# Last layer's score as a rank-two product, its value product in plain float32, and the next group's rows turned beside the score

### Which function is being tuned?

```python
h = jnp.maximum(_layernorm(x, axis=-1), 0.0)
Wh = jnp.einsum('bnf,fo->bno', h, W)              # W: 256 x 256
s1 = Wh @ a1                                      # one number a node
s2 = Wh @ a2
e = s1[:, :, None] + s2[:, None, :]               # 64 x 64 a graph
e = jnp.where(e >= 0, e, 0.2 * e)
e = jnp.where(adj_matrix[None] == 0, -jnp.inf, e)
attention = jax.nn.softmax(e, axis=-1)
x = x + jnp.einsum('bij,bjo->bio', attention, Wh)
```

### What was edited?

The score's two sums are now rows. Six products of 512 columns (`rank_rows`), whose weights are zero but for two columns, put s1 into row 0 and s2 into row 32 of `pS`. ScalarE copies row 0 into `own`, VectorE row 32 into `other`; the opposite rows of these two tiles hold ones, and the rest zeros, set once by GpSimd. The score is then the mask product and one plain float32 product a tile, `own` by `other`. Between the rows and the score TensorE does half of the projection and the turning of the next group's rows. The values and the turned probabilities stay in plain float32, one product a tile instead of three, and VectorE's two lo halves of them are gone. The halves of the turned rows and the reciprocals of the sums get a second buffer. ScalarE takes the next group's hi halves ahead of the exponential; VectorE takes their lo halves ahead of the sum, and the residual sum of group g + 2 at the head of step g, where that of group g + 3 stood at the end.

```diff
-        wa_hi, wa_lo = sb("e_wa_hi", [P, KD, 2, P], F32R), sb("e_wa_lo", [P, KD, 2, P], F32R)
+        wa_hi, wa_lo = sb("e_wa_hi", [P, KD, P], F32R), sb("e_wa_lo", [P, KD, P], F32R)
+        S1, S2 = 0, 32
...
+        hT_hi, hT_lo = ([sb(f"e_hT{n}{b}", [P, KD, GROWS], F32R) for b in range(2)] for n in ("hi", "lo"))
+        v = [sb(f"e_v{b}", [P, GT, D]) for b in range(2)]
         e = sb("e_e", [P, GT, NODES])
-        top, total, inv = sb("e_top", [P, GT]), sb("e_total", [P, GT]), sb("e_inv", [P, GT])
+        top, total, inv = sb("e_top", [P, GT]), sb("e_total", [P, GT]), [sb(f"e_inv{b}", [P, GT]) for b in range(2)]
         prob = sb("e_prob", [P, GT, P])
...
+        probT = sb("e_probT", [P, GT, P])
         pT = ps("e_pT", [P, KD, GROWS])
...
+                nc.gpsimd.memset(f32(wa_hi[:, :, :]), 0.0).then_inc(sem["cleared"], 1)
+                nc.gpsimd.memset(f32(wa_lo[:, :, :]), 0.0).then_inc(sem["cleared"], 1)
+                nc.gpsimd.memset(own[:, :], 0.0).then_inc(sem["cleared"], 1)
+                nc.gpsimd.memset(other[:, :], 0.0).then_inc(sem["cleared"], 1)
+                pool.wait_ge(sem["cleared"], 4)
+                nc.gpsimd.memset(own[S2:S2 + 1, :], 1.0).then_inc(sem["cleared"], 1)
+                nc.gpsimd.memset(other[S1:S1 + 1, :], 1.0).then_inc(sem["cleared"], 1)
+                pool.wait_ge(sem["cleared"], 6)
...
+                def rank_rows(g, b):
+
+                    hi, lo = hT_hi[b % 2], hT_lo[b % 2]
                     pe.wait_ge(sem["h_lo"], g + 1)
                     pe.wait_ge(sem["h_hi"], g + 1)
                     wait(pe, sem["e_done"], 2 * g)
                     flat = pS[:, :, :].rearrange("p t r -> p (t r)")
-                    nc.tensor.matmul(flat, ident_r[:, :], mask[:, :, :].rearrange("p t r -> p (t r)"), start=True, stop=False)
                     for k in range(KD):
-                        mm3(nc, flat, wa_hi[:, k, 1, :], wa_lo[:, k, 1, :], hT_hi[:, k, :], hT_lo[:, k, :], False, False)
+                        last = mm3(nc, flat, wa_hi[:, k, :], wa_lo[:, k, :], hi[:, k, :], lo[:, k, :], k == 0, k == KD - 1)
+                    last.then_inc(sem["rank_mm"], 1)
...
+                def score(g):
+
+                    if isinstance(g, int) and g == 0:
+                        pe.wait_ge(sem["cleared"], 6)
+                    pe.wait_ge(sem["own_done"], g + 1)
+                    pe.wait_ge(sem["other_done"], g + 1)
+                    nc.tensor.matmul(pS[:, :, :].rearrange("p t r -> p (t r)"), ident_r[:, :],
+                                     mask[:, :, :].rearrange("p t r -> p (t r)"), start=True, stop=False)
                     for t in range(GT):
                         c = slice(t * P, (t + 1) * P)
-                        for k in range(KD):
-                            last = mm3(nc, pS[:, t, :], hT_hi[:, k, c], hT_lo[:, k, c], wa_hi[:, k, 0, :], wa_lo[:, k, 0, :],
-                                       False, t == GT - 1 and k == KD - 1)
+                        last = nc.tensor.matmul(pS[:, t, :], own[:, c], other[:, c], start=False, stop=t == GT - 1)
                     last.then_inc(sem["s_mm"], 1)
...
+                def project(g, b, tiles):
+                    hi, lo = hT_hi[b % 2], hT_lo[b % 2]
+                    wait(pe, sem["v_done"], g)
+                    for t in tiles:
                         c = slice(t * P, (t + 1) * P)
                         for k in range(KD):
-                            last = mm3(nc, pW[:, t, :], hT_hi[:, k, c], hT_lo[:, k, c], w_hi[:, k, :], w_lo[:, k, :],
+                            last = mm3(nc, pW[:, t, :], hi[:, k, c], lo[:, k, c], w_hi[:, k, :], w_lo[:, k, :],
                                        k == 0, k == KD - 1)
-                    last.then_inc(sem["w_mm"], 1)
+                    if GT - 1 in tiles:
+                        last.then_inc(sem["w_mm"], 1)
...
                 def attend(g, b):
-                    pe.wait_ge(sem["v_lo_done"], g + 1)
-                    pe.wait_ge(sem["p_hi_done"], g + 1)
-                    pe.wait_ge(sem["p_lo_done"], g + 1)
+                    pe.wait_ge(sem["v_done"], g + 1)
+                    pe.wait_ge(sem["p_done"], g + 1)
                     wait(pe, sem["out_done"], g)
                     for t in range(GT):
-                        last = mm3(nc, pO[:, t, :], p_hi[:, t, :], p_lo[:, t, :], v_hi[b % 2][:, t, :], v_lo[b % 2][:, t, :],
-                                   True, True)
+                        last = nc.tensor.matmul(pO[:, t, :], probT[:, t, :], v[b % 2][:, t, :], start=True, stop=True)
                     last.then_inc(sem["o_mm"], 1)
...
                 def step(g, b):
-                    score(g)
-                    project(g)
+                    rank_rows(g, b)
+                    project(g, b, range(GT // 2))
                     if exists(g + 1):
                         turn(g + 1)
+                    score(g)
+                    project(g, b, range(GT // 2, GT))
                     if exists(g - 1):
                         attend(g - 1, b - 1)
-                    turn_prob(g)
                     if exists(g + 3):
                         rows(g + 3)
+                    turn_prob(g)
...
                 def step(g, b):
+                    act.wait_ge(sem["rank_mm"], g + 1)
+                    if isinstance(g, int) and g == 0:
+                        act.wait_ge(sem["cleared"], 6)
+                    nc.scalar.activation(own[S1:S1 + 1, :], pS[S1:S1 + 1, :, :].rearrange("p t r -> p (t r)"), ACT.Copy)\
+                        .then_inc(sem["own_done"], 1)
                     if exists(g + 3):
                         second_norm(g + 3)
                     act.wait_ge(sem["s_mm"], g + 1)
                     wait(act, sem["exp_done"], 2 * g)
                     for r in blocks:
                         nc.scalar.activation(e[r, :, :], pS[r, :, r], ACT.Copy).then_inc(sem["e_done"], 1)
+                    if exists(g + 1):
+                        relu(g + 1, b + 1)
                     act.wait_ge(sem["soft"], SOFT * g + 3)
                     wait(act, sem["t3"], g)
                     for r in blocks:
                         nc.scalar.activation(prob[r, :, r], e[r, :, :], ACT.Exp).then_inc(sem["exp_done"], 1)
                     act.wait_ge(sem["w_mm"], g + 1)
                     wait(act, sem["o_mm"], g - 1)
-                    nc.scalar.activation(v_hi[b % 2][:, :, :], pW[:, :, :], ACT.Copy).then_inc(sem["v_hi_done"], 1)
-                    if exists(g + 1):
-                        relu(g + 1)
-                    act.wait_ge(sem["t3"], g + 1)
-                    nc.scalar.activation(p_hi[:, :, :], pP[:, :, :], ACT.Copy).then_inc(sem["p_hi_done"], 1)
+                    nc.scalar.activation(v[b % 2][:, :, :], pW[:, :, :], ACT.Copy).then_inc(sem["v_done"], 1)
                     if exists(g + 2):
                         normalise(g + 2, b + 2)
+                    act.wait_ge(sem["t3"], g + 1)
+                    nc.scalar.activation(probT[:, :, :], pP[:, :, :], ACT.Copy).then_inc(sem["p_done"], 1)
...
+                    dve.wait_ge(sem["cleared"], 6)
+                    pair = slice(S1, 2 * S2, S2)
+                    for full, hi, lo in ((wa[:, :, :], wa_hi[:, :, pair], wa_lo[:, :, pair]),
+                                         (w_raw[:, :, :], w_hi[:, :, :], w_lo[:, :, :])):
                         link(V.tensor_copy(hi, full))
                         link(V.tensor_tensor(lo, full, f32(hi), ALU.subtract))
...

                 def add_x(g, b):

-                    rows = x3[b % NX]
                     dve.wait_ge(landed[b % 2], 8 * (g - b % 2) + 16)
                     dve.wait_ge(sem["t1"], g + 1)
-                    V.tensor_tensor(rows, pTr, xt[b % 2], ALU.add).then_inc(sem["x3_done"], 1)
+                    wait(dve, sem["out_done"], g - 3)
...
                         dve.wait_ge(sem["soft"], SOFT * g + n[0])

                     if exists(g + 2):
-                        offset(g + 2)
+                        add_x(g + 2, b + 2)
+                    dve.wait_ge(sem["own_done"], g + 1)
+                    V.tensor_copy(other[S2:S2 + 1, :], pS[S2:S2 + 1, :, :].rearrange("p t r -> p (t r)"))\
+                        .then_inc(sem["other_done"], 1)
+                    if exists(g + 2):
+                        measure(g + 2, b + 2)
                     dve.wait_ge(sem["e_done"], 2 * g + 2)
                     link(V.scalar_tensor_tensor(out=e[:, :, :], in0=e[:, :, :], scalar=LEAK, in1=e[:, :, :],
                                                 op0=ALU.mult, op1=ALU.max))
                     link(V.tensor_reduce(top[:, :], e[:, :, :], AX.X, ALU.max))
                     link(V.tensor_tensor(e[:, :, :], e[:, :, :], top[:, :].unsqueeze(2).to_broadcast([P, GT, NODES]), ALU.subtract))
-                    dve.wait_ge(sem["v_hi_done"], g + 1)
-                    V.tensor_tensor(v_lo[b % 2][:, :, :], pW[:, :, :], f32(v_hi[b % 2][:, :, :]), ALU.subtract)\
```

(98 more changed lines are left out.)

### Where does the old version spend its time?

How to read it: one execution, slowest core, us unless ns; L and a number is a source line. 1 busy time by engine, 2 the same in 40 slices (tenths; PEclk the granted TensorE clock), 3 DMA queues, 4 the chain that set the end, 5 groups by cost and what they waited for, 6 DMA issues and landing times. The chain is left out here.

```text
span 2276.4 us, 34367 instructions
## 1 busy us (share of the span) xinstructions
PE 2016.7 (89%) x12664; PEld 1663.1 (73%) x12664; DVE 1287.5 (57%) x2689; ACT 972.1 (43%) x1641; POOL 218.6 (10%) x197
## 2 busy tenths in 40 slices
PE   7998999999999999999927998989886886957887
PEld 6997888888999998888814575665645765747777
DVE  6554664444555555454355665657445776765776
ACT  2544653333343333232204636445341445635553
POOL 1100000000100010101114301101000110000000
PEclk9999999999999999999958999999997998978999
DMA  3201000000000000010042223132203110011221
GB/s 107 75 0 38 0 37 0 0 0 37 1 0 0 0 0 1 1 74 0 0 152 74 84 68 111 57 129 77 91 14 115 55 55 1 0 39 56 75 75 64
DMA packets 83585, 100.38 MB, mean 44 GB/s; under 512 B 9248, under 2 KB 75552, under 8 KB 81184
## 3 DMA queue, kind: packets, MB, share of 16 engines
q1 hardware_dynamic: 83488, 99.07, 13.1%
HBM read 62.16 MB, written 33.55 MB: 42 GB/s over the span
## 5 line engine op out<-in xcount | busy, mean ns | idle before, releaser
L535 ACT ACTIVATE b_gate<-b_pG,b_bias 128x512 f32<-128x512 f32 (+1 forms) x504 | 304.1, 633 | 365.6 <-PE b_pG L51 364.9
L49 PE MATMUL b_pG<-b_xshi,b_whi 128*128 128x512 f32 (+1 forms) x1008 | 367.6, 365 | 6.1 <-DVE b_xslo L584 5.9
L50 PE MATMUL b_pG<-b_xslo,b_whi 128*128 128x512 f32 (+1 forms) x1008 | 367.1, 364 | 0.0
L51 PE MATMUL b_pG<-b_xshi,b_wlo 128*128 128x512 f32 (+1 forms) x1008 | 367.0, 364 | 0.0
L580 DVE CAST b_xshi<-HT 128x512 fp32r<-128x512 f32 (+3 forms) x144 | 59.7, 456 | 274.8 <-PE b_pG L51 274.6
L49 PEld LDWEIGHTS b_pG<-b_xshi,b_whi 128*128 128x128 f32 x1008 | 189.9, 188 | 33.2 <-DVE b_xslo L584 6.1
L50 PEld LDWEIGHTS b_pG<-b_xslo,b_whi 128*128 128x128 f32 x1008 | 189.8, 188 | 25.7
L51 PEld LDWEIGHTS b_pG<-b_xshi,b_wlo 128*128 128x128 f32 x1008 | 189.8, 188 | 25.7
L49 PE MATMUL b_pG<-b_hshi,b_whi 128*128 128x512 f32 (+1 forms) x576 | 205.1, 356 | 0.0
L51 PE MATMUL b_pG<-b_hshi,b_wlo 128*128 128x512 f32 (+1 forms) x576 | 205.1, 356 | 0.0
L50 PE MATMUL b_pG<-b_hslo,b_whi 128*128 128x512 f32 (+1 forms) x576 | 205.1, 356 | 0.0
(11 more groups left out here) (348 smaller groups left out, 4186.8 us busy)
## 6 DMA issues: line engine op xcount, KB each, us to landing
a_xt<-in_x SPq DMA_DIRECT2D x16, 512.0 KB, 5.6
h_scratch<-HT SPq DMA_DIRECT2D x4, 2048.0 KB, 9.0
c_xt<-in_x SPq DMA_DIRECT2D x16, 512.0 KB, 3.8
c_hst<-h_scratch SPq DMA_DIRECT2D x16, 512.0 KB, 5.0
x_scratch<-c_xt SPq DMA_DIRECT2D x16, 512.0 KB, 3.0
c_x<-x_scratch SPq DMA_DIRECT2D x32, 256.0 KB, 4.0
x_scratch<-c_x SPq DMA_DIRECT2D x32, 256.0 KB, 2.1
d_xt<-x_scratch SPq DMA_DIRECT2D x16, 512.0 KB, 3.7
```

Of the source, the lines that this page charges most:

```text
L49: nc.tensor.matmul(out, w_hi, x_hi, start=first, stop=False)
L50: nc.tensor.matmul(out, w_hi, x_lo, start=False, stop=False)
L51: return nc.tensor.matmul(out, w_lo, x_hi, start=False, stop=last)
L535: nc.scalar.activation(gate[s][:, g, 0:plan.n], pG[s][:, g, 0:plan.n], SIG[g], bias=bias[:, plan.p - 1, 2 * g + s:2 * g + s + 1])\
```

### What were the times without the change?

| | |
|---|---|
| profiled execution | 2278.18 us |
| its span in the trace | 2276.4 us |
| TensorE busy, whole span | 2016.7 us (89%) |
| VectorE busy | 1287.5 us (57%) |
| ScalarE busy | 972.1 us (43%) |
| GpSimd busy | 218.6 us (10%) |
| 2000 to 2050 us: TensorE busy, granted clock | 22.50 us, 0.72 |
| 2050 to 2100 us | 39.59 us, 0.84 |
| 2100 to 2150 us | 41.67 us, 0.99 |
| 2150 to 2200 us | 42.75 us, 1.00 |
| 2200 to 2250 us | 43.15 us, 0.93 |

### What happened to the run time?

The edit saved 2.2% of the run time.

The changed kernel takes 2232.27 us (median of four runs, 2230.07 to 2232.98) against 2280.95 us of the kernel before (2276.26 to 2288.2) on the same chip. The ratio is 0.9777, with a 95% interval of 0.9762 to 0.9793: 48.7 us less, or 2.2%. The span of the profiled execution falls from 2276.4 to 2230.5 us, 45.9 us less, and all of it lies in the last layer: from the first transfer of that layer to the end the kernel before needs 255.7 us (2020.70 to 2276.4) and the changed one 207.8 us (2022.73 to 2230.5), 47.9 us less. In a later run, the changed kernel with the old score, one of five executions took 3908.71 us at a granted clock of 0.886, and it is left out there as slow.

What follows compares the result with a forecast made beforehand. The prediction took TensorE with one wait on VectorE's lo half to bound the loop; a group falling from 13.38 to about 10.7 us saves 2.7 us in 15 periods, 40 us, giving 2239 us, range 2228 to 2254 us.

Steps and rivals of the forecast that it cites:

- TensorE bounds the loop together with one wait: Last-layer group loop: of 13.38 us a group, about 11.0 us is TensorE's own work and 2.42 us its wait for VectorE.
- The sum: New group period: TensorE's work of about 9.8 us plus about 0.9 us of idling, so about 10.7 us.
- VectorE's round: VectorE's work for one group, stated as about 9.7 us, nearly as long as the new period.
- TensorE's work: TensorE's own time a group: from about 11.0 us to about 9.8 us, by 1.6 us removed and 0.45 us added.
- four plain float32 products of 128 columns: New score: about 1.0 us in place of 24 narrow passes of 2.63 us, removing 1.6 us a group.
- the plain value product: Value product: twelve passes, about 1.4 us, become four plain float32 products, about 1.9 us, adding 0.45 us.
- The wait: TensorE's idling for the lo half: a 4.1 us chain from the score's end, 3.3 us covered, about 0.9 us left.
- 15 periods give back 2.7 us each, 40 us, and the layer's start and end 1 or 2 us: Last layer's saving: 2.7 us in each of 15 periods, 40 us; its start and end change by 1 or 2 us.
- The row copies hide: New row copies on ScalarE and VectorE, about 0.6 us each, hide behind TensorE's half projection and turning of rows.
- The way to the other side: Rows' round trip through ScalarE and VectorE unhidden, over 3 us a group, near 2292 us; slower by over 0.5%: 0.02.

### Why was the prediction right?

The forecast was 2239 us with 2228 to 2254 us as its range; 2232.27 us came. The way and nearly the size were right, but the step on what set the pace before was wrong, and that this did no harm was in part luck.

The main cause of the outcome: in the middle of the layer the pace of the kernel before was set by a round through VectorE, ScalarE and GpSimd of 13.4 us a group, and the change shortens that round and TensorE's work together, to 10.2 us a group. The 12 periods in the middle fell from 161.3 to 122.0 us. Three measurements bear this out. With the score's 24 narrow products left out of the kernel before, 2.63 us a group, it took 2274.9 us instead of 2281.5, and a group still took 13.38 us. With nothing but VectorE's 0.16 us offset moved behind the softmax steps, it took 2265.7 us. With all of the change but the new score, it took 2245.2 us, and there TensorE was busy 100.00 of 100 us.

Step by step:

- "TensorE bounds the loop together with one wait" failed. TensorE did wait 2.42 us for the lo half, but at that wait it was the engine with time to spare: 2.63 us less work for it left a group at 13.38 us. The step took the engine that is busy longest (84.42 of 100 us, from 2100 to 2200 us) for the one that sets the pace, and never followed VectorE's own order around, where the two idle times of 2.0 and 1.2 us both ended on work that hung on VectorE itself. The Trainium skill, "Perfetto Trace Analysis", section "Identifying the Most-Contended Engine", says to optimize first the engine of highest occupancy, for TensorE going by the share of its weight loads and its use of peak. Weight loads fill 80.80 us of that stretch against VectorE's 73.05 us, and the run with TensorE's work cut shows that TensorE was the wrong one in these groups.
- The sum came out nevertheless. It took the old period as measured, 13.38 us, and worked out only the new one, as TensorE's work plus a wait at the end of the chain from the score through its copy, the softmax steps and the lo half. After the change the timeline shows that chain without a gap: forecast at 4.1 us, it takes 4.12 us. With 0.69 us of VectorE work added to each group the changed kernel took 2233.5 us, and a group still 10.19 us.
- Luck lies in VectorE's round. That it would fit below the new period was only stated, as "about 9.7 us"; it came to 9.3 to 9.5 us (10.19 less the 0.69 to 0.87 us that VectorE waits for the score copy). The forecast has no term for the offset behind the softmax steps, a move that the change makes too and that alone took 15.8 us off the kernel before.
- TensorE's work was forecast at 9.8 us and is 9.48 us (10.19 less 0.71). Two terms were priced too dear: four plain float32 products of 128 columns, forecast at 1.0 us, took 0.80 us, and the plain value product, forecast at 1.9 us, took 1.73 us. Both were priced from the length of a record of eight products in the first layer, 2.02 us, and a record carries the modelled end of its last product: the four products here have a record of 1.05 us, and the next product starts 0.80 us after the first of them. The wait was forecast at 0.9 us and is 0.71 us. Together that is the 0.5 us by which the forecast of 10.7 us a group was too long.
- "15 periods give back 2.7 us each, 40 us, and the layer's start and end 1 or 2 us" was short in the sum, as 47.9 us came, and off in its parts. Twelve periods in the middle gave 39.3 us, 3.3 us each. The last two, where VectorE has no further group's rows to add and already waited 2.2 us for the score copy in the kernel before, gave 4.7 us, what follows them 2.5 us, and what lies ahead of the second softmax start 1.4 us.
- "The row copies hide" held: TensorE comes to the score 0.6 us after the second is done.
- The way to the other side, in which the round trip of the rows stands open, costs over 3 us a group and takes the kernel to 2292 us, did not come: VectorE starts its row copy at 2144.93, 0.1 us after ScalarE's ends.

How the 48.7 us divides depends on the order: the score's narrow products, left out of the kernel before, give 6.6 us, and replaced last by the rank-two product they give 13 us; the offset's place alone gives 15.8 us, a value product in plain float32 alone 11.1 us, and all but the score about 36 us. Not tried were the order of the hi half, the exponential and the lo half without the plain values, the second buffer of the turned rows' halves, and the turning of the next rows on the other side of the score; their shares stay open.

### What carries over to other kernels?

An engine that waits is not by that the engine that sets the pace: follow each engine's order once around the loop, and look for the round whose idle times all end on work that hangs on the same round. Here one operation of 0.16 us that waited for another engine ahead of work that was ready cost about 1.3 us a group; put what waits behind what is ready. And price a change by the loop that it leaves, naming who sets it before and after, since a saving off the round is worth little until the round is shorter: 2.63 us a group of TensorE's work was worth 6.6 us in 16 groups, nearly all of it at the two ends of the loop.

### What did the runs show of the hardware?

- A copy of one row costs as much as one of a full tile: ScalarE took 0.59 us for 1x512 and 0.58 us for 128x512, and VectorE 0.68 us for its 1x512 copy out of the accumulator, against 0.69 us for its subtraction of 128x512 out of it in the kernel before. The Trainium skill, "ScalarE: Activation LUTs", section "What ACT_TABLE_LOAD costs", gives 186 ns + 0.833 ns for each element of a partition where scale and bias are immediates; an estimate from that for 512 elements is 612 ns, and the trace's 0.59 us lies 4% below it.
- A plain float32 product of 256 columns took 0.43 us of TensorE (four in 1.73 us, 2113.70 to 2115.43 with all of the change but the new score), against 0.12 us for a float32r pass of the same size (the projection's 24 in 2.92 us, 2141.51 to 2144.43 in the kernel before). The Trainium skill, "FP8 and Floating Point Precision", section "TensorE Precision Notes", has true float32 as four passes; 0.43 is 3.6 times 0.12. So the plain value product is dearer on TensorE than the three passes, 1.73 us against 1.52 us (2145.22 to 2146.74 in the kernel before), 0.2 us a group. It is still the better choice here: it frees VectorE of 1.92 us, and alone it took 11.1 us off the kernel.
- With 128 columns the difference is smaller: four plain products took 0.80 us, 0.20 us each, and the narrow float32r passes 0.11 us each (24 in 2.63 us), 1.8 times and not four.
- The granted clock fell when TensorE had less to do, and it did not matter to the pace in these groups. Without the 24 narrow products TensorE was busy 73.33 us from 2100 to 2200 us at a mean granted clock of 0.90, where it had been busy 84.42 us at 1.00, and a group took 13.38 us in both.
